# Expert outputs of the first group by way of a scratch tensor in HBM and a gather by token, in a slot-attention and switch-FFN kernel

**Trace summary.** How to read it: one execution, slowest core, us unless ns; L and a number is a source line. 1 busy time by engine, 2 the same in 40 slices (tenths; PEclk the granted TensorE clock), 3 DMA queues, 4 the chain that set the end, 5 groups by cost and what they waited for, 6 DMA issues and landing times.

```text
span 150.7 us, 2787 instructions
## 1 busy us (share of the span) xinstructions
PE 129.8 (86%) x1039; PEld 97.4 (65%) x1039; DVE 99.5 (66%) x315; ACT 82.4 (55%) x160; POOL 24.5 (16%) x45
## 2 busy tenths in 40 slices
PE   0798999899899898998978439799999999999960
PEld 0594666485475564754846337699988897989740
DVE  2974971597896997986988899456685330352461
ACT  1645683646837746667348289281982146243630
POOL 4641904000403104004000330006000000000000
PEclk9999999999999999999999755999999999999998
DMA  4999970000000000000000000000000000040004
GB/s 124 276 194 335 390 257 0 0 0 2 4 0 0 0 0 4 0 2 0 4 0 0 0 0 0 0 4 2 0 4 0 0 0 4 0 139 4 0 0 139
DMA packets 7852, 7.12 MB, mean 47 GB/s; under 512 B 408, under 2 KB 5792, under 8 KB 7840
## 3 DMA queue, kind: packets, MB, share of 16 engines
q1 hardware_dynamic: 7404, 6.76, 14.5%
q10 hardware_dynamic: 436, 0.20, 0.6%
HBM read 5.91 MB, written 1.05 MB: 46 GB/s over the span
## 4 chain that ended last, share of the span: by engine, by line
PE 76%; ACT 11%; DVE 7%; DMA 2%; issue 1%; ACTq 0%
PE ps L1257 10%; PE ps L1245 10%; PE ps L1081 9%; PE ps L1062 7%; PE ps L1055 7%; PE ps L1166 7%; PE ps L1271 5%; PE ps L1089 5%; ACT z_b L408 5%; PE ps L1038 2%; DMA x_tok<-in_x_dram 2%; PE ps L960 2%; PE ps L1011 2%; PE ps L1290 1%; PE ps L1021 1%; PE ps L948 1%
## 5 line engine op out<-in xcount | busy, mean ns | idle before, releaser
L1245 PE MATMUL ps<-h,W_t 128*128 128x128 f32 x128 | 15.9, 277 | 0.9 <-ACT h L444 0.8
L403 ACT ACTIVATE ps<-ps,half_b 128x512 f32<-128x512 f32 x12 | 7.9, 662 | 15.7 <-PE ps L1062 15.7
L1245 PEld LDWEIGHTS ps<-h,W_t 128*128 128x128 f32 x128 | 15.1, 192 | 2.1 <-issue 1.3
L1089 PE MATMUL ps<-attn,VW 32*128 32x256 f32 x144 | 12.9, 426 | 3.3 <-DVE ps L683 2.4
L883 DVE TENSOR_TENSOR y_lo<-ps,y_hi 128x256 fp32r<-128x256 f32 x8 | 3.4, 425 | 18.5 <-ACT y_hi L523 18.5
L1081 PE MATMUL ps<-h,whhT 128*128 128x256 f32 x48 | 13.5, 403 | 1.2 <-ACT z_b L408 1.2
L1062 PE MATMUL ps<-h,whhT 128*128 128x256 f32 x48 | 13.3, 398 | 0.0
L683 DVE SCALAR_TENSOR_TENSOR ps<-r_b,ps 128x512 f32<-128x512 f32 x12 | 7.8, 692 | 7.6 <-ACT r_b L396 7.6
L1089 PEld LDWEIGHTS ps<-attn,VW 32*128 32x128 f32 x144 | 5.7, 183 | 10.2 <-DVE ps L683 4.8
L1081 PEld LDWEIGHTS ps<-h,whhT 128*128 128x128 f32 x48 | 8.2, 189 | 5.9 <-ACT z_b L408 3.2
L1055 PE MATMUL ps<-h,whhT 128*128 128x256 f32 x48 | 11.6, 381 | 0.0
(11 more groups left out here) (161 smaller groups left out, 275.3 us busy)
## 6 DMA issues: line engine op xcount, KB each, us to landing
W_t<-in_L_ffn_W_dram SPq DMA_DIRECT2D x1, 2048.0 KB, 9.6
x_tok<-in_x_dram SPq DMA_DIRECT2D x4, 256.0 KB, 3.7
out_dram<-h SPq DMA_DIRECT2D x4, 256.0 KB, 2.3
n_b<-in_L_xattn_gru_whh_dram SPq DMA_DIRECT2D x1, 192.0 KB, 4.1
n_b<-in_L_xattn_gru_wih_dram SPq DMA_DIRECT2D x1, 192.0 KB, 3.1
n_b<-in_ctx_dram ACTq DMA_DIRECT2D x1, 64.0 KB, 3.0
Wq_t<-in_L_xattn_Wq_dram SPq DMA_DIRECT2D x1, 64.0 KB, 3.8
n_b<-in_L_xattn_Wk_dram ACTq DMA_DIRECT2D x1, 64.0 KB, 3.5
```

Source lines behind the costliest of these rows:

```text
L403: nc.scalar.activation(HV[i], HV[i], ACT.Identity, bias=half_b[:, 2:3]).then_inc(s["hb"], 1)
L1089: last = mm(to[:, hf, :], VW[b][p:p + M, gate * P:(gate + 1) * P], attn[g][p:p + M, :], start=False, stop=True, skip_group_check=True)
L1245: last = mm(hid_bank[e][:, j * BG * CAP:(j + 1) * BG * CAP], W1_t[:, ex_, j * P:(j + 1) * P], rhs, start=True, stop=True)
```

**Starting point.**

| | us |
|---|---|
| median of 3 runs | 152.14 (151.98 to 152.35) |
| the profiled execution, its time | 152.54 |
| its span, first to last instruction | 150.7 |
| busy: TensorE / VectorE / ScalarE / GpSimd | 129.8 / 99.5 / 82.4 / 24.5 |

**Task.**

```
def _L0_ffn_ref(token_inputs, Wg, W1, W2):
    capacity = int(N * CAPACITY_FACTOR // E)              # 512 // 8 = 64
    dispatch, combine = _route(token_inputs, Wg, capacity)
    expert_inputs = jnp.einsum('bnd,bnec->becd', token_inputs, dispatch)
    h = jax.nn.gelu(jnp.einsum('becd,edh->bech', expert_inputs, W1))
    expert_outputs = jnp.einsum('bech,ehd->becd', h, W2)
    output = jnp.einsum('becd,bnec->bnd', expert_outputs, combine)
    return output

x = x + _L0_xattn_ref(_layernorm(x, axis=-1), ctx_1024, ...)
x = x + _L0_ffn_ref(_layernorm(x, axis=-1), L0_ffn_Wg, L0_ffn_W1, L0_ffn_W2)
```

**Change tried.** For group A the way back changes. ScalarE's `y_out(s)` copies `y` whole, in float32, to `y_sb`, and SP stores it to `y_rows`, a tensor in HBM of 1024 rows (two batches of 512 slots) of 512 bytes, in four DMAs of 128 KB, one per step. VectorE's `source_rows(i)` turns the slots of a batch into row numbers. GpSimd, after all its other work and once the four stores have landed, issues eight indirect DMAs, four per batch; each brings 128 rows of `y_rows` to the partitions of their tokens, in `y_tok`, 64 KB. Dropped tokens' numbers lie beyond the bound and bring nothing; `y_tok` was set to zero by a memset on GpSimd before the first `rho_step`. VectorE's `gated_rows(b)` multiplies by the gate and adds `x`. The arithmetic with high and low parts is left out for this group. Group B keeps its way.

The diff, cut to its core:

```
+            for k in range(NP):
+                sp.wait_ge(ysb, k + 1)
+                sp.dma_start(y_rows.ap().rearrange("(i k p) d -> k p i d", i=BG, p=P)[k],
+                             y_sb[:, k, :, :]).then_inc(y_put, 16)
             for b in range(B):
                 sp.wait_ge(fin, (C, 2 * C, 3 * C, 3 * C + 1)[b])
...
+            nc.gpsimd.memset(y_tok[:, :, :], 0.0).then_inc(y_zero, 1)
             rho_step(0, 0)
...
+            def fetch_rows(b):
+
+                for n in range(b * C, (b + 1) * C):
+                    nc.gpsimd.indirect_dma_start(
+                        out=y_tok[:, n, :], out_offset=None, in_=y_rows.ap(),
+                        in_offset=bass.IndirectOffsetOnAxis(ap=row_of[:, n:n + 1], axis=0),
+                        bounds_check=BG * E * CAP - 1, oob_is_err=False).then_inc(y_got[b], 16)
+
+            pool.wait_ge(y_zero, 1)
+            pool.wait_ge(idx, BG)
+            pool.wait_ge(y_put, 16 * NP)
+            fetch_rows(0)
+            fetch_rows(1)
...
+            def y_out(s):
+                act.wait_ge(yP, s + 1)
+                nc.scalar.activation(y_sb[:, s, :, :],
+                                     y_bank[s % 2][:, 0:BG * D].rearrange("p (b d) -> p b d", d=D),
+                                     ACT.Copy).then_inc(ysb, 1)
...
             gelu(0)
-            rows_out(0)
-            rows_out(1)
             x2_out(2)
             x2_out(3)
             gelu(1)
-            y_high(0)
+            y_out(0)
...
             gelu(4)
-            summed_out(0)
-            summed_out(1)
...
+            def source_rows(i):
+
+                cs = slice(i * C, (i + 1) * C)
+                dve.wait_ge(pl, 5)
+                v.tensor_scalar(row_of[:, cs], slot[:, cs], float(i * E * CAP), None, ALU.add).then_inc(idx, 1)
+
+            def gated_rows(b):
+                dve.wait_ge(y_got[b], 16 * C)
+                for n in range(b * C, (b + 1) * C):
+                    c = n - b * C
+                    v.scalar_tensor_tensor(out=res[:, b, c * D:(c + 1) * D], in0=y_tok[:, n, :],
+                                           scalar=gate[:, n:n + 1], in1=x2_tok[:, n, :],
+                                           op0=ALU.mult, op1=ALU.add).then_inc(fin, 1)
...
-            combine_hot(0)
+            source_rows(0)
+            source_rows(1)
...
-            y_low(2)
-            combine_hot(3)
-            y_low(3)
             combine_hot(4)
+            combine_hot(5)
             y_low(4)
-            combine_hot(5)
-            dve.wait_ge(gt, 1)
-            gated_out(0)
-            gated_out(1)
             y_low(5)
             combine_hot(6)
+            dve.wait_ge(gt, 1)
+            gated_rows(0)
             y_low(6)
             combine_hot(7)
+            gated_rows(1)
             y_low(7)
...
             def down(s):
                 k = s % NP
                 pe.wait_ge(hidC, 2 * (s + 1))
-                if s >= 2:
-                    pe.wait_ge(yl, s - 1)
+                if s >= NP + 2:
+                    pe.wait_ge(yl, s - NP - 1)
+                elif s >= 2:
+                    pe.wait_ge(ysb, s - 1)
...
-                if k == NP - 1:
-                    pe.wait_ge(accD, BG * (g + 1))
-                    pe.sem_inc(accP, 1)
...
             up(0)
-            slot_rows(0)
-            slot_rows(1)
             x2_back(2)
             x2_back(3)
...
             down(1)
-            combine(0)
             up(3)
             dispatch(2)
             down(2)
-            combine(1)
             dispatch(3)
             down(3)
-            combine(2)
             slot_rows(2)
             slot_rows(3)
             up(4)
-            combine(3)
             up(5)
             down(4)
-            back(0)
-            back(1)
             up(6)
```

More of the change, by code:

```diff
@@ L164, in slot_attention_and_switch_ffn @@
         comb = [sb(f"comb{k}", [P, B, N], f32r) for k in range(2)]
+        y_sb = sb("y_sb", [P, NP, BG, D])
+        y_tok = sb("y_tok", [P, CG, D])
+        row_of = sb("row_of", [P, CG], mybir.dt.uint32)
+        y_rows = nc.dram_tensor("y_rows", [BG * E * CAP, D], f32)
         y_hi = sb("y_hi", [P, 2, B, D], f32r)
@@ L205, in slot_attention_and_switch_ffn @@
         out_done = sem("out_done")
+        ysb, y_put, idx, y_zero = (sem(n) for n in ("ysb", "y_put", "idx", "y_zero"))
+        y_got = sems("y_got", BG)
         pool_set, dve_set, fold_set = (sem(n) for n in ("pool_set", "dve_set", "fold_set"))
@@ L447, in rows_out @@
             def rows_out(b):
-                act.wait_ge(srP, b + 1)
+                act.wait_ge(srP, b - BG + 1)
                 nc.scalar.activation(srow[:, b, :], row_bank[b][:, :], ACT.Copy).then_inc(srC, 1)
@@ L527, in summed_out @@
             def summed_out(b):
-                act.wait_ge(accD, b + 1)
+                act.wait_ge(accD, b - BG + 1)
                 nc.scalar.activation(oT[:, b, :], acc_bank[b % BG][:, :], ACT.Copy).then_inc(oTs, 1)
             gelu(0)
-            rows_out(0)
-            rows_out(1)
             x2_out(2)
@@ L542, in _ @@
             x_high(3)
-            y_high(1)
+            y_out(1)
             gelu(3)
             dispatched_out(2)
-            y_high(2)
+            y_out(2)
             dispatched_out(3)
-            y_high(3)
+            y_out(3)
             rows_out(2)
@@ L561, in _ @@
             act.wait_ge(gt, 2)
-            act.wait_ge(backP, B)
+            act.wait_ge(backP, B - BG)
             for c in range(C):
@@ L870, in combine_hot @@
             def combine_hot(s):
-                if s >= 2:
-                    dve.wait_ge(accP, s - 1)
                 g, k = divmod(s, NP)
+                if k >= 2:
+                    dve.wait_ge(accP, k - 1)
                 for b in range(BG * g, BG * (g + 1)):
-                    dve.wait_ge(srC, b + 1)
+                    dve.wait_ge(srC, b - BG + 1)
                     v.tensor_scalar(comb[s % 2][:, b, :], srow[:, b, :], pair_iota[:, k:k + 1], None,
@@ L879, in y_low @@
             def y_low(s):
-                dve.wait_ge(yh, s + 1)
-                if s >= 2:
-                    dve.wait_ge(accP, s - 1)
+                dve.wait_ge(yh, s - NP + 1)
+                if s >= NP + 2:
+                    dve.wait_ge(accP, s - NP - 1)
                 v.tensor_tensor(y_lo[:, s % 2, 0:BG, :],
@@ L900, in _ @@
             x2_shift(3)
-            y_low(0)
-            combine_hot(1)
             place(1)
@@ L905, in _ @@
             x_low(2)
-            y_low(1)
-            combine_hot(2)
             dispatch_hot(3)
@@ L910, in _ @@
             scale_logits(1)
-            y_low(2)
-            combine_hot(3)
-            y_low(3)
             combine_hot(4)
+            combine_hot(5)
             y_low(4)
-            combine_hot(5)
-            dve.wait_ge(gt, 1)
-            gated_out(0)
-            gated_out(1)
             y_low(5)
             combine_hot(6)
+            dve.wait_ge(gt, 1)
+            gated_rows(0)
             y_low(6)
             combine_hot(7)
+            gated_rows(1)
             y_low(7)
             gates(1)
-            dve.wait_ge(accD, B)
+            dve.wait_ge(accD, BG)
             v.tensor_copy(oT[:, B - 1, :], acc_bank[BG - 1][:, :]).then_inc(oTv, 1)
@@ L1144, in slot_rows @@
                 pe.wait_ge(pl, 6 * g + 6)
[L1145 to L1148, removed]
+                pe.wait_ge(xeC, B)
                 for c in range(C):
@@ L1264, in combine @@
                 g, k = divmod(s, NP)
-                pe.wait_ge(yl, s + 1)
-                if g > 0 and k == 0:
-                    pe.wait_ge(oTs, BG * g)
+                pe.wait_ge(yl, k + 1)
                 for i in range(BG):
-                    pe.wait_ge(cmb, BG * s + i + 1)
+                    pe.wait_ge(cmb, BG * k + i + 1)
                     for part in (y_hi, y_lo):
@@ L1285, in back @@
                 else:
-                    pe.wait_ge(oTs, b + 1)
-                if b < BG:
-                    pe.wait_ge(srC, B)
+                    pe.wait_ge(oTs, b - BG + 1)
                 for c in range(C):
```

6 lines of the change are left out of this document (3 added, 3 removed).

**Estimate beforehand.** TensorE's unbroken matmul chain in the expert stage was taken to bound the kernel; 0.84 + 4.32 + 0.14 + 0.2 + 1.02 = 6.5 us removed, so 152.14 - 6.5 = 145.6 us, range 145.2 to 150.0.

**After the run.** Faster: a run takes 4.0% less time than it did.

The changed kernel takes 146.25 us (median of 4 runs, 145.97 to 146.47), the kernel before 152.06 in the same series. The ratio is 0.960, with a 95% interval of 0.957 to 0.963. The forecast was 145.6, in a range of 145.2 to 150.0. The profiled execution took 146.29 us, with a span of 144.5.

A forecast was written before the change was run, and what follows sets the result against it.

The forecast's parts named there:

- The bound: Expert stage, 96.45 to 144.10 us: TensorE matmuls back to back, so removing a group shortens the kernel by its length.
- The sum of what leaves TensorE: Expert stage: slot rows 0.84, four combines 4.32, drain 0.14, next up 0.2, transposes back 1.02; together 6.5 us saved.
- the lower end of the range: Whole kernel: 145.2 us, if a little more goes with refills between matmul groups.
- The close spot at `up(5)`: TensorE at up(5), directly behind up(4): gelus ready with 0.2 and 0.25 us to spare; a miss costs 0.3 at most.
- The way through HBM: Group A's copy out, store and eight gathers: store landed at 120.7 us, batch 1's rows in at 131.0, cost hidden.
- 4.2 us of room: Before gated_rows(1) on VectorE: margin between batch 1's rows arriving at 131.0 us and being needed at 135.2.
- The value of 1.0: GpSimd's price per gather in us, taken from its power on 128x4, between bounds of 0.38 and 1.64.
- The deadline: VectorE before gated_rows(1): batch 1's rows needed by 135.2 us; each us later adds a us at the end.
- The turning point to slower: GpSimd's gathers: above 2.3 us per gather the kernel is slower than before; that slower rival had chance 0.13.
- The rival of gathers in turn: GpSimd's gathers run one behind the other, each paying its landing: 149.5 us, or 148.3 by the skill's fit; chance 0.07.
- the late rivals: Gathers late at gated_rows(1): 146.6 to 151.8 us, chance 0.17; or slower than before, such as 161.5, chance 0.13.
- the bound of 132.7: GpSimd's gathers: time in us when they end if all VectorE's work from 120.7 to 131.0, 1.7 us, is added.

The follow-up runs named there:

- the three spare gathers: The changed kernel with three extra gathers into a spare tile issued ahead of the eight: 147.71 us, ratio 0.973.

**Why the prediction came out as it did.**

- **The bound** held. The chain of the stage was matmuls from end to end, and the stage got shorter by what was taken out less the 0.8 us of the next point. TensorE's queue without the DMAs gave the same stage length, 41.99 us.
- **The sum of what leaves TensorE** was 6.5 and is 5.68 in the stage. This is the term that was mis-sized. The working read four combines at 1.12, 1.13, 1.13 and 0.94 and the transposes back at 1.02, as if each piece's length was its own. But 0.2 of each of the three long combines and of the transposes is what any group pays behind a `down`. It stayed, and now stands in `up(3)` (1.98), the dispatch at 113.96 (2.04), the slot rows (1.04) and `up(6)` (1.98). That is 0.8 us; the pair `up(4)`, `up(5)` took 3.74 instead of 3.62, another 0.1. The hint was in the earlier trace rows: the combine at 124.88, behind an `up`, is 0.94, and those behind a `down` 1.12. The working took both as they stood and did not ask why they differ. The reason given for the lower end of the range, that a little more goes with refills between groups, had the sign wrong: this part does not go.
- **The close spot at `up(5)`** held: no wait for a gelu shows in the chain.
- **The way through HBM** had the right steps in the right order, but wrong sizes, and these used up 2 of the 4.2 us of room. The store landed sooner (1.8 us, not 2.3), the first gather began about 1.0 us after that landing and not at once (121.1 against 120.7), a gather came every 1.30 us and not every 1.0, and a landing took 2.5 and not 2.3. So the last rows were in at about 133.0 and not at 131.0. The value of 1.0 was right for the busy time alone, and by luck, since it came from a power on four values; the 0.30 between two was missed.
- **The deadline** held to 0.4 us: the profile puts it at 135.6, which the three spare gathers bore out, and the working at 135.2; past it, each us cost a us, until TensorE's clock fell as well. The turning point to slower, 2.3 us a gather, was not tested as such: with seven spare gathers, which made the rows 9.1 us later, the kernel was 1.5% slower than before (ratio 1.007 to 1.023).
- **The rival of gathers in turn** fell. They overlap: one is issued every 1.30 and lands 2.5 after its issue. The Trainium skill's fit (DMA: Bandwidth & Descriptors, section "Anatomy of one DMA — SWDGE (gpsimd) path"), 2.15 us for 64 KB as an estimate, is near the 2.5 from issue to landing, and does not hold as a price per gather.
- **The time**: 145.6 was forecast and 146.25 measured, since the stage gave 0.8 us less than the sum said. By the medians the gain was 5.81 us, near the 5.68 of the stage. The 0.47 us that the profile after was ahead where the stage began (0.34 of it the dispatch at 88.92, 6.29 for 6.63 before, where the clock is at half in part) is not shown to come from the change: the profiled execution of before stood 0.48 us above the median of its runs. The result lies 1.05 us above the lower end of the range and 3.75 below the upper one, which was set so high for the late rivals.
- **Smaller readings.** The granted clock is under nine tenths in four slices and not in three, as the last slice shows eight; TensorE does nothing there. And VectorE's work from 120.7 to 131.0 left out `gated_rows(0)`, put at 1.1 us from 130.1, 0.9 of it in that time; with it the bound of 132.7 becomes 133.6, still inside the deadline. Nothing in the sum hung on either.

**What to carry to other kernels.**

Where one engine's queue is the chain, price a group of instructions by what its follower costs with and without it, not by its own piece: look for the same group behind another neighbour, as 0.94 and 1.12 here. A round trip through HBM with eight gathers replaced matmuls for nothing here, as the last row, in 14.7 us after the last store was issued (118.3 to 133.0), was due only at 135.6; work out that deadline in the order of the queue that waits, and keep 2 us for a slow landing, such as the one of 4.72 where 2.6 is the median. Store runs and not single numbers where the order can be restored later, as 2.3 against 8.9 us here, and let no engine's queue wait for such a store ahead of one that is due.

**What the runs showed of the hardware that was not expected.**

- Behind `down` (weights of 64 columns) the next group (weights of 128 columns) costs 0.2 us more, be it an `up`, a dispatch, the slot rows, the transposes or a combine (0.94 behind an `up`, 1.12 behind a `down`); the weight loader has a gap of 0.17 there. No run changed the width of the weights, so that the width is the cause is not shown.
- A store of 1024 separate numbers of 4 bytes took 8.9 us to land; 256 runs of 16 bytes took 1.9 to 2.3, where a store of 256 KB in long runs takes 2.3. A load of one 4 KB line spread over 128 partitions (512 KB) took 4.0 or 4.1, and 5.8 where two stores of `y` followed it at once.
- GpSimd's indirect DMA of 128 rows of 512 bytes: 1.00 us, 0.30 to the next, 1.28 for the first; from issue to landing a median of 2.5 to 2.7, the longest of a profile 3.3 to 3.9, and once 4.72, for a reason left open.
- The stretch ahead of the expert stage differs between executions. The dispatch of group A, 16 matmuls on a clock that is at half (1.2 GHz) for part of them, took 5.32 us in one profile of the changed kernel and 6.29 and 6.30 in two others, and 6.71 without the DMAs. The one of 5.32 had begun 1.0 us later, and in all three the stage began at 95.98 to 96.02; without the DMAs it began at 97.19. Such differences are as large as the smaller effects studied here, so these were read from the length of the stage.
